# The first up-projection weights into the third residual buffer, ahead of the seventh transpose; the second group's weights behind the eighth

**Profiler page.** How to read it: one execution, slowest core, us unless ns; L and a number is a source line. 1 busy time by engine, 2 the same in 40 slices (tenths; PEclk the granted TensorE clock), 3 DMA queues, 4 the chain that set the end, 5 groups by cost and what they waited for, 6 DMA issues and landing times.

```text
span 1915.1 us, 25694 instructions; the slowest of 8 cores (1902.4 to 1915.1 us)
## 1 busy us (share of the span) xinstructions
PE 1826.5 (95%) x9532; PEld 843.4 (44%) x9532; DVE 781.4 (41%) x1152; ACT 405.4 (21%) x673; POOL 102.0 (5%) x184
## 2 busy tenths in 40 slices
PE   6679999999995699999999999999999999999999
PEld 5544444444442244444444444444443344444445
DVE  7994705000353455555655555555523320000000
ACT  5752031011000122222222222222212220000000
POOL 4000000000000000000000000000010010000100
PEclk9889999999998899999999999999999999999999
DMA  9940008453468366666666666666698384671930
GB/s 158 159 61 1 1 0 143 91 122 64 110 189 116 72 108 110 101 102 107 107 108 109 103 104 103 106 110 104 102 168 190 101 134 117 120 144 48 170 90 23
DMA packets 87096, 199.92 MB, mean 104 GB/s; under 512 B 24256, under 2 KB 57280, under 8 KB 75584
## 3 DMA queue, kind: packets, MB, share of 16 engines
q0 software_dynamic: 38208, 134.23, 44.6%
q1 hardware_dynamic: 43840, 55.53, 10.8%
q10 hardware_dynamic: 4928, 8.52, 1.4%
HBM read 294.72 MB, written 25.17 MB: 167 GB/s over the span
## 4 chain that ended last, share of the span: by engine, by line
PE 92%; DMA 5%; another core or an unknown queue 1%; DVE 1%; POOL 1%; issue 1%; ACT 0%; DVEq 0%; ACTq 0%; SPq 0%; POOLq 0%
PE pp L1044 38%; PE pp L1197 20%; PE pp L962 9%; PE pp L991 6%; PE pp L1006 5%; PE pp L952 3%; PE pp L1248 3%; DMA arena<-xT 3%; DMA arena<-arena 2%; PE pp L1158 1%; PE pp L1185 1%; PE pp L826 1%; PE pp L1013 1%; PE pp L1110 1%; PE pp L860 1%; PE pp L883 1%
## 5 line engine op out<-in xcount | busy, mean ns | idle before, releaser
L1044 PE MATMUL pp<-arena 128*128 128x512 bf16 x3360 | 738.8, 380 | 36.9 <-DVE arena L681 33.2
L1044 PEld LDWEIGHTS pp<-arena 128*128 128x128 bf16 x3360 | 324.4, 98 | 435.7 <-issue 55.1
L1197 PE MATMUL pp<-arena 128*128 128x512 bf16 x1792 | 392.3, 379 | 0.2 <-DVE arena L753 0.2
L1197 PEld LDWEIGHTS pp<-arena 128*128 128x128 bf16 x1792 | 172.7, 98 | 217.3 <-issue 13.5
L962 PE MATMUL pp<-arena 128*128 128x512 bf16 x768 | 167.8, 379 | 0.0
L796 DVE TENSOR_TENSOR arena<-arena,pp 128x512 f32<-128x512 f32 x31 | 19.7, 684 | 307.2 <-PE pp L1197 251.3
L704 DVE TENSOR_TENSOR arena<-arena,pp 128x512 f32<-128x512 f32 x90 | 61.8, 686 | 148.8 <-PE pp L1044 148.8
L962 PEld LDWEIGHTS pp<-arena 128*128 128x128 bf16 x768 | 74.5, 98 | 91.7 <-issue 3.4
L991 PE MATMUL pp<-arena 128*128 128x512 bf16 x512 | 110.7, 379 | 0.0
L1006 PE MATMUL pp<-arena 128*128 128x512 bf16 x512 | 110.7, 379 | 0.0
L442 ACT COPY arena<-pp 128x512 f32<-128x512 f32 x90 | 52.7, 587 | 219.3 <-PE pp L1044 219.3
(11 more groups left out here) (109 smaller groups left out, 1401.0 us busy)
## 6 DMA issues: line engine op xcount, KB each, us to landing
arena<-w1H POOLq DMA_DIRECT2D x32, 1024.0 KB, 11.4
arena<-w3H POOLq DMA_DIRECT2D x32, 1024.0 KB, 10.1
arena<-w2H POOLq DMA_DIRECT2D x64, 512.0 KB, 7.9
arena<-xT POOLq DMA_DIRECT2D x32, 512.0 KB, 51.1
arena<-wvH POOLq DMA_DIRECT2D x16, 512.0 KB, 6.2
arena<-woH POOLq DMA_DIRECT2D x4, 2048.0 KB, 25.0
arena<-xT SPq DMA_DIRECT2D x8, 1024.0 KB, 6.9
x_scratch<-arena SPq DMA_DIRECT2D x8, 1024.0 KB, 3.9
```

The costliest lines, as they stand in the source:

```text
L1044: mm = e.matmul(dst, wts[:, c, :], mov[:, c, :], start=(k in (1, 2, 5) and c == 0), stop=(c == 7), skip_group_check=True)
L1197: mm = e.matmul(bank[4 * (p % 2) + tc], hp[tg][:, b, tc * 128:(tc + 1) * 128], w2_sb[q % 16][:, b % 4, :], start=(b == 0), stop=(b == 63))
```

**Old kernel.**

| what | value |
|---|---|
| time, median of 3 | 1916.68 us (1916.23 to 2129.39) |
| the profiled execution | 1916.63 us |
| its span on the slowest core (core 1) | 1915.1 us |
| spans of cores 0, 2, 4, 6 | 1902.4 to 1903.1 us |
| spans of cores 1, 3, 5, 7 | 1912.6 to 1915.1 us |
| TensorE busy on core 1 | 1826.5 us, 95% |
| chain that ended last, TensorE's share | 92% |
| chain, the line "DMA arena<-arena" | 2% |

**Reference program.**

```python
def _fwht(x):                                    # Walsh-Hadamard transform, / sqrt(n)
    ...
x = L0_attn_hidden_states                        # (2, 4096, 2048) f32
h = _layernorm(x)
qf, kf = h @ Wq.T, h @ Wk.T                      # rank 64, the same scores in all heads
attn = softmax(qf @ kf.T)
x = x + (attn @ (h @ Wv.T)) @ Wo.T               # W_v, W_o: 2048 x 2048
h = _layernorm(x)
hidden = silu(h @ W1.T) * (h @ W3.T)             # W1, W3: 8192 x 2048
x = x + _fwht(hidden) @ W2.T                     # W2: 2048 x 8192
```

**Modification.** The first group's W3 buffer moves from `xb[0]`'s place to `xb[2]`'s, and `w1_sum` the other way. Its load waits for the store of chunk 5 and for the sixth transpose, instead of the store of chunk 6 and its normalization. The load of the second W1 group, and with it that of the second W3 group behind it in GpSimd's order, waits for all eight transposes. The first weight sums of W1 move behind the last normalization, and wait for the store of chunk 6.

```diff
-        w3_sb = [carve(off, BF16, 2, 16, 128) for off in (R0 + 104 * KB, R0 + 72 * KB)]
-        w1_sum = {k: carve(R0 + (120 + 2 * i) * KB, BF16, 8, 128) for i, k in enumerate((2, 3, 4))}
+        w3_sb = [carve(off, BF16, 2, 16, 128) for off in (R0 + 120 * KB, R0 + 72 * KB)]
+        w1_sum = {k: carve(R0 + (104 + 2 * i) * KB, BF16, 8, 128) for i, k in enumerate((2, 3, 4))}
...
                 elif m == 1:
                     e.wait_ge(s_wom, 32)
+                    e.wait_ge(s_y2t, 16 * NI)
...
                 if m == 0:
-                    e.wait_ge(s_xst[0], 48)
-                    e.wait_ge(s_y2n, 7)
+                    e.wait_ge(s_xst[2], 32)
+                    e.wait_ge(s_y2n, 6)
+                    e.wait_ge(s_y2t, 16 * 6)
...
             def g_sums(m):
                 e.wait_ge(s_w1[m % 2], 16 * (m // 2 + 1))
                 if m == 0:
-                    e.wait_ge(s_xst[2], 32)
+                    e.wait_ge(s_xst[0], 48)
...
-                    if ob == 1 and ic == NI - 1:
-                        g_sums(0)
                     if ob == 2 and ic >= 5:
                         y2_sums(ic - 5)
...
             norm2(NI - 1)
+            g_sums(0)
             y2_sums(3)
```

**Estimate beforehand.** TensorE was taken as the bound, idling behind the seventh transpose. Core 1's 1915.1 - 33.2 = 1881.9 us, with 1.5 us between span and time, gave 1883.4; for a little remaining overlap, 1884 us, range 1879 to 1896.

**After the run.** The edit saved 1.7% of the run time.

The changed kernel took 1883.98 us against 1916.45 us for the kernel before: a ratio of 0.9833, with a 95% interval of 0.9819 to 0.9846. The prediction was 1884. The slowest core's span went from 1915.1 to 1882.1 us, and all eight cores now end within 3.6 us of each other (1878.5 to 1882.1), where the odd ones had ended some 10 us behind the even ones. Lines of the changed kernel are numbered one or two higher than those of the kernel before: the DMA transpose is L296, the W1 load L256, the W3 load L264, the up-projection product L1045.

The account below looks back on a forecast made before the run.

Parts of the forecast that it names:

- What bounds the kernel there: TensorE bounds the kernel, but idles 33.17 us (core 1) for VectorE's last residual block, held by the 39.31 us seventh transpose.
- The start of the first W3 load: After the sixth transpose lands, at about 582.2 us; landing at 592.3, meeting only the seventh transpose's first 0.7 us.
- The eighth transpose: Its issue moves from 637.86 to about 604.7 us; it lands 5.96 us later, at 610.6.
- The second group's loads: Start at 610.6 us, land at about 621 and 631; products need W1 at about 629, W3 some 10 later: no wait.
- The moved weight sums: The moved weight sums fit into the wait for the eighth transpose; no separate size given.
- The sum: Idle time taken off: core 1 ends at 1915.1 - 33.2 = 1881.9 us, core 0 at 1902.4 - 20.8 = 1881.6.
- The way to the other side: First W3 load still in flight at the seventh transpose: both drag 39 us, second group late, 1920 us; chance of slower 0.02.
- The measure behind that price: Overlap of first W3 load and seventh transpose: 0.7 us forecast; if still in flight, both drag for 39 us.

**Why the prediction was right, and where it was not.**

The main cause of the measured outcome is that weight loads no longer stretch the last two DMA transposes of the second normalization, while the first W3 weights still arrive in time. Before, the seventh transpose took 39.3 us from issue to landing on the slowest core, and TensorE stood idle for 33.2 us; after, it took 6.2 us on the slowest core, and that wait is gone. The parts were run alone: the early W3 load without the later second group took 1896.5 us, the later second group without the early W3 load 1903.5, both 1884.0, neither 1916.45. With all three loads behind the eighth transpose, so that the first W3 weights came late, the kernel took 1896.9.

- **What bounds the kernel there** was read rightly: TensorE idle behind the seventh transpose, with VectorE between them. One thing was not seen: VectorE's order is only the first of three waits. With the differences that need the seventh transpose moved behind the last normalization, the kernel took 1915.6 us, since TensorE then waited 18.2 us for the W3 weights, which landed 29.1 us after their issue, and 15.2 us for the eighth transpose.
- **The start of the first W3 load**, forecast at 582.2, was 582.26 on core 5. It landed after 11.0 us instead of 10.1, so it met 2.0 us of the seventh transpose instead of 0.7, and that one took 6.2 us. It landed at 597.47, and VectorE came to it at 597.56: nothing was lost, by 0.1 us.
- **The eighth transpose** was forecast at 604.7 with its landing at 610.6; it was issued at 604.42 and landed at 610.46.
- **The second group's loads** were forecast to land at 621 and 631 without a new wait. They landed at 621.8 and 626.6, and 112 matmuls ran through. The moved weight sums fitted in as forecast: VectorE was done with them 3.5 us before it could go on behind the eighth transpose.
- **The sum** held for core 1: forecast 1881.9, measured 1881.5. For core 0 the term was mis-sized: 20.8 us off gave 1881.6, and the core gained 22.6 and ended at 1879.8. The prediction let the eighth transpose keep its length; on core 0 it went from 6.74 us to 4.28. In the profiled execution the slowest core is now core 5, for which the prediction made no sum: its 33.0 us of idle time off 1913.2 would give 1880.2, and it ended at 1882.1, as its eighth transpose went from 4.49 us to 6.04. So the mechanism was right and its terms hold to some 2 us; that 1883.98 fell on the forecast 1884 is luck.
- **The way to the other side was mispriced.** The prediction said that a W3 load still in flight when the transpose starts would let both drag for 39 us, to 1920 us. With the W3 load alone started 3.7 us ahead of the transpose, the transpose took 10.1 to 11.2 us and the kernel 1888.8; even with it 0.4 us behind, as before, the transpose took 27.5 us on core 1 and the kernel 1903.5.
- **The measure behind that price does not carry.** The prediction judged the harm by how long load and transpose overlap. On core 0 a transpose takes 4.2 us and this load 8.2 when little disturbs them, so a load 3.7 us ahead and one 0.4 us behind would both overlap the transpose for about 4 us; the first made it 6.4 us longer, the second 18.8. And a load issued 2.6 us behind it, before the transpose had landed, cost nothing: the load's first packet came behind the transpose's last, the transpose landed in 4.3 to 4.9 us and the kernel took 1883.75, as fast as the change. What decides is when the load starts, and the wait for the sixth transpose is one of at least two good places for it. The later place would seem not to need the exchange of buffers: the store of chunk 6, for which the old place waits, had landed 2.9 us before that load was issued (590.45 against 593.33 on core 0). No run tried this.

**What to carry to other kernels.**

Look at the landing time of each DMA transpose, not only at the median: for one that takes several times the others, look for a load in another queue that was issued shortly behind it (0.4 us here, for 19.7 to 27.9 us instead of 4.3), or ahead of it and was still under way (10.1 to 17.9 us). Move that load, by a wait on the transpose's completion or on work a few microseconds later (2.6 us behind the transpose's issue was just enough here), and keep the first data of the next stage early, if need be by exchanging buffers so that one comes free sooner. Where several waits share a cause, taking away the one that the chain shows may bring nothing, as here; take away the cause.

**What the runs showed of the hardware.**

How one 1 MB weight load, cast on its way, and one 0.5 MB transpose treat each other depends on when the load is issued, counted from the issue of the transpose. In each case the loads of the second weight group waited for the eighth transpose:

| the load is issued | the transpose lands after, 8 cores | kernel |
|---|---|---|
| 9 us ahead | 4.2 to 6.2 us | 1884.0 us |
| 3.7 us ahead | 10.1 to 11.2 us | 1888.8 us |
| 0.4 us behind | 19.7 to 27.9 us | 1903.5 us |
| 2.6 us behind | 4.3 to 4.9 us | 1883.75 us |

With the load 3.7 us ahead, the transpose landed 1.8 us behind the load on every core, and SyncE's issue of it was held for most of that time (8.6 of 10.7 us on core 0); with two loads 4 us ahead of the eighth transpose it landed 1.8 us behind the second of them, and the issue was held likewise (14.5 of 16.5 us). With the load 0.4 us behind, the issue took its usual 1.8 to 2.0 us, and both were stretched beyond the sum of what they take apart: 23.0 and 22.8 us on core 0, where they take 4.2 and 8.2 us in the changed kernel.

Behind the transpose, the cases line up with how many of its 2080 packets have yet to start when the load's first packet starts: 24 to 51% with the load 0.4 us behind; 6% with it 0.95 us behind, which one core of the kernel with VectorE's order changed did, and the transpose landed after 7.5 us; none with it 2.6 us behind. Within the first of these the delay does not follow the share, and between 6 and 24% there is no case.

The Trainium skill, in "DMA: Bandwidth & Descriptors", section "Queues, rings and completion order", says that each DMA engine takes turns between the queues that have work for it, one packet at a time. By that rule alone, taking the trace's packets for those of the rule, the transpose would wait for at most nine weight packets on each engine (144 packets in 16 engines) of some 0.64 us, which they take on core 0 in the changed kernel (68.1% of 16 x 8.5 us), an estimate of 5.8 us; the trace shows a delay of 18.8 us. Beside the transpose the weight packets took twice as long, 1.31 us on average (51.1% of 16 x 23 us), and those of the first 5 us 4.4. So turns between packets of the usual length do not explain it here, and what it is that stretches the packets is left open. Open, too, is why the odd cores were hit harder by three loads (38.2 to 39.3 us against 26.8 to 27.5 on the even ones), and whether a load without a cast would do the same; neither was tried.
